# A transformer block on one core: head-innermost Q and K weights, a new order of units and routing, and transfers issued by ScalarE

## The chip, the core and the metric

One Trainium2 chip, of which the kernel uses one core. The core has TensorE (matmul), VectorE, ScalarE and GpSimd for the arithmetic, SyncE for issuing transfers, and 16 DMA engines. The engines run their own instruction streams in program order and meet at semaphores. The metric is the device time of one execution in microseconds (us). Before the change three runs gave 2666.32, 2673.17 and 2679.2 us, a median of 2673.17.

## The reference

Sixteen sequences of 512 tokens go through one block of width 512, 16 heads of 32, all in float32.

```
x = emb_table[ids] * sqrt(128) + posenc           # (16, 512, 128) -> channels first
xc = causal_conv1d(x, conv_w, kernel 3) + conv_b
h = concat(x, softmax_over_rows(x) @ spos0, xc, softmax_over_rows(xc) @ spos1)   # (16, 512, 512)
z = layernorm(h)
q, k, v = z@Wq.T+bq, z@Wk.T+bk, z@Wv.T+bv         # 16 heads of 32
h2 = h + softmax(q k^T / sqrt(32)) v @ Wout.T + bout
y = layernorm(h2)
xf = layernorm(y) * gamma + beta
tile = argmax of sign(xf) . tile signature, over the 8 tiles of the best of 8 clusters
slice = the 8 columns of xf that belong to tile; min and max of the slices per tile, over all tokens
u = clip((slice - min) / (max - min)); cell = int(16 u)
delta = (bases[tile, j, cell] + slopes[tile, j, cell] * (16 u - cell)) * scale[tile]
out = h2 + y, with delta added in the 8 columns of tile
```

The minimum and maximum of a tile run over all 8192 tokens, so the spline values come at the very end.

## The kernel before

Work goes through a software pipeline of batches (one sequence each) and slots. `run_batches` (L153) calls each engine's `batch(b, phase)` for b from -2 to 16; a batch has 16 slots, four for each of four groups of four heads (`SLOTS = G * KT`). In slot t of batch b, group g = t // 4 and key block kt = t % 4, the engines do the group's scores for one block of 128 keys ("S", four matmuls, one for each head, L668), their exponentials on ScalarE (L893), the product of the slot before with V ("PV", L691), and around that whatever the lists of the head of the file put there: "M" steps (score matmuls in the other orientation, whose row maxima VectorE takes, L659 and L1112, for a later group), "SUM" (row sums on TensorE, L701) in slots with kt 1 and 3, and "U" parts of units.

A unit is a piece of TensorE work with its evacuation "E": Q0 to Q3 and K0 to K3 (the projections of the four groups), V0 to V3, ZT0 to ZT3 (transposes of z), OUT0 to OUT3 (output projection), MT0 to MT3 (transpose of a group's shift rows), and the front units EX, CONV, SEL0T, XCT, EXT0, SEL1T and EXT1, which make h of a later batch. `UNITS` says in which slot a unit runs and for which batch relative to b. Units take turns on two PSUM banks in the order of this list (`BANK`), and a unit waits until its bank's last user has been evacuated (`wait_bank`). `order_of_slots` (L111) lays the steps of a slot in one order, which all engines follow: the first M, the four S, PV, SUM and the units' parts interleaved with the remaining M. `E` stands two steps behind the last part of its unit.

Q, K and V are products in three passes of a high and a low part, and Q and K are kept so as well: `to_stack` (L479) copies the halves `qk_hi` and `qk_lo` of one unit from SBUF to a stack of 96 rows of one group of heads. A unit's 128 rows are four heads of 32, so it takes four transfers for the high half, four for the low half and one that copies the high half within the stack, after a wait for the first four. SyncE issues them in program order with everything else: `shift_rows` (L499) puts the negated row maxima, transposed, into two further rows of the stack, whose product with rows of ones subtracts the maximum inside the score matmul; `norm_gather`, `norm_spill` and `norm_spread` (L506 to L516) carry the row sums through VectorE's reciprocal (L1116) and back as a full tile; `spill`, the store of the residual (`BASE_SLOT`) and its reload (`RELOAD_SLOT`) move h through HBM.

The shift of a group is made by VectorE at the start of the slot with kt 3 (L1097, L1099), after the maxima and, in program order, after the reciprocal; MT transposes it in the same slot, ScalarE copies it (L832), and the group's first score in the next slot waits for the rows in the stack (`shift_in`).

The second normalisation and the routing of the batch before run beside this in pairs of row tiles: `ln2` on GpSimd (`LN2_SLOT`), two activations for each tile on ScalarE (`NORM_SLOT`, L860, L864), `affine` on GpSimd, signs on ScalarE, `route` and `pick` on VectorE (L1011, L1047) and `mask_xf` on GpSimd. `xf` has room for one pair. At the end the spline stage reads the tables and GpSimd scatters the deltas (L1359). Setup splits the weights into high and low parts (L770, L940), one instruction for each 128x2048 tile.

## Time and profile before

| what | value |
|---|---|
| median of three runs | 2673.17 us |
| profiled execution | 2669.6 us, span 2667.8 us |
| mean granted TensorE clock | 0.884 |
| TensorE (PE) busy | 2129.6 us, 80% of the span |
| VectorE (DVE) busy | 1461.0 us, 55% |
| GpSimd (POOL) busy | 1304.2 us, 49% |
| ScalarE (ACT) busy | 1106.0 us, 41% |
| HBM traffic | 29 GB/s over the span |

Busy time is the time in which an engine has an instruction under way; register work, waits and the issuing of transfers are not counted. TensorE's matmuls overlap, so a busy TensorE is not at its peak. "Idle before" names the instruction or transfer that released the waiting engine. The clock column of a window is the granted TensorE clock, with 1.00 for 2.4 GHz and 0.50 for 1.2 GHz. SPq rows are SyncE's queue, and their duration is the time of issuing.

### The profile page before, as it was taken

How to read it: one execution, taken by the hardware profiler on the slowest of the kernel's cores; microseconds unless marked ns; L12 is line 12 of the kernel's file. 1: busy time of each engine (PE TensorE's matmuls, PEld its weight loads, DVE VectorE, ACT ScalarE, POOL GpSimd, SP SyncE). 2: the span in 40 equal slices, each digit the busy share in tenths (PEclk: the TensorE clock that was granted, in tenths of full speed). 3: DMA queues.
4: the chain of work that ended last, by engine and by line, in shares of the span. 5: the costliest groups of instructions: out<-in, count | busy, mean ns of one | idle time of the engine just before them, and what ended most of it. 6: DMA issues, size and time to landing. Idle time of an engine off the chain costs nothing.

```text
span 2667.8 us, 35844 instructions
## 1 busy us (share of the span) xinstructions
PE 2129.6 (80%) x9004; PEld 1177.4 (44%) x9004; DVE 1461.0 (55%) x2825; ACT 1106.0 (41%) x2100; POOL 1304.2 (49%) x1604
## 2 busy tenths in 40 slices
PE   4889888888988888888888888888888888895490
PEld 2545444444444444444444454444444444441370
DVE  4445564655655564555555555655565555654580
ACT  3344444544444444444443444444453444342200
POOL 1234454454445454464446454454455454455377
PEclk7989998998988999898989999888999899897555
DMA  3323232323223231323223232323323232221022
GB/s 115 88 65 85 65 86 51 96 61 80 73 65 86 69 85 50 95 69 75 75 69 83 66 87 56 86 68 77 77 68 85 61 89 60 69 57 32 16 2 2
DMA packets 132082, 182.82 MB, mean 69 GB/s; under 512 B 55696, under 2 KB 58640, under 8 KB 127760
## 3 DMA queue, kind: packets, MB, share of 16 engines
q1 hardware_dynamic: 120592, 175.83, 25.5%
q0 software_dynamic: 11264, 4.46, 1.6%
q8 instruction: 83, 1.36, 0.2%
q14 instruction: 143, 1.17, 0.1%
HBM read 43.60 MB, written 34.34 MB: 29 GB/s over the span
## 4 chain that ended last, share of the span: by engine, by line
PE 56%; SPq 12%; issue 9%; DVE 7%; ACT 7%; POOL 5%; DMA 4%; ACTq 0%; DVEq 0%; POOLq 0%
PE ps_u L587 16%; PE ps_u L638 9%; PE ps_m L659 8%; PE ps_t L668 7%; PE ps_v L691 6%; SPq L494 4%; PE ps_s L701 4%; SPq L491 4%; POOL out_h L1359 3%; DMA q_stack<-shift_t 2%; DMA rc<-recip 2%; ACT xf L860 2%; ACT emb L787 1%; PE ps_u L623 1%; PE ps_u L581 1%
## 5 line engine op out<-in xcount | busy, mean ns | idle before, releaser
L893 ACT ACTIVATE prob<-ps_t 128x512 f32<-128x512 f32 x1024 | 587.0, 598 | 976.5 <-PE ps_t L668 942.8
L1112 DVE TENSOR_REDUCE row_max<-ps_m 128x1 f32<-128x512 f32 x1024 | 697.3, 687 | 531.4 <-PE ps_m L659 527.6
L1317 POOL TENSOR_TENSOR prob<-prob 128x512 f32<-128x512 f32 x512 | 640.2, 1277 | 504.9 <-ACT prob L893 250.8
L668 PE MATMUL ps_t<-q_stack,k_stack 98*128 98x512 f32 x1024 | 486.1, 486 | 120.3 <-DMA q_stack<-shift_t 101.3
L659 PE MATMUL ps_m<-k_stack,q_stack 96*128 96x512 f32 x1024 | 499.4, 488 | 46.2 <-DVE row_max L1112 38.1
L638 PE MATMUL ps_u<-wo,attn_t 128*128 128x512 f32 x512 | 290.3, 671 | 89.1 <-DVE z_t_lo L976 67.5
L659 PEld LDWEIGHTS ps_m<-k_stack,q_stack 96*128 96x128 f32 x1024 | 203.2, 198 | 298.6 <-issue 145.5
L668 PEld LDWEIGHTS ps_t<-q_stack,k_stack 98*128 98x128 f32 x1024 | 204.6, 200 | 226.6 <-DMA q_stack<-shift_t 114.3
L691 PE MATMUL ps_v<-prob,v 128*32 128x512 f32 x2048 | 296.0, 651 | 0.0
L638 PEld LDWEIGHTS ps_u<-wo,attn_t 128*128 128x128 f32 x512 | 105.4, 214 | 179.9 <-issue 89.8
L1300 POOL TENSOR_TENSOR xf<-xf,gamma 128x512 f32<-128x512 f32 x64 | 81.5, 1273 | 203.2 <-ACT xf L860 203.2
L701 PE MATMUL ps_s<-prob,ones 128*32 128x512 f32 x1024 | 159.0, 675 | 0.8 <-POOL prob L1317 0.8
L980 DVE SCALAR_TENSOR_TENSOR qk_lo<-ps_u,bqk,qk_hi 128x512 fp32r<-128x512 f32 x128 | 95.5, 746 | 108.4 <-ACT qk_hi L824 108.1
L1359 POOL DMA_INDIRECT out_h<-sel_t,beta x64 | 100.7, 1573 | 68.2 <-DVE sel_t L1223 36.1
L1329 POOL TENSOR_TENSOR back_h<-back_h,bout 128x512 f32<-128x512 f32 x64 | 80.1, 1282 | 108.6 <-DMA back_h<-out_h 100.7
L1308 POOL TENSOR_TENSOR xf<-xf,onehot 128x1024 f32<-128x1024 f32 x32 | 64.5, 2016 | 132.0 <-DVE onehot L1040 131.9
L824 ACT ACTIVATE qk_hi<-ps_u,bqk 128x512 fp32r<-128x512 f32 x128 | 87.6, 685 | 92.8 <-PE ps_u L587 92.8
L587 PE MATMUL ps_u<-wv_hi,z_t_hi 128*128 128x512 f32 x256 | 116.4, 455 | 0.2 <-DVE qk_lo L980 0.2
L587 PE MATMUL ps_u<-z_t_hi,wq_hi 128*128 128x512 f32 x256 | 111.9, 437 | 1.5 <-DVE z_t_lo L976 1.5
L642 PE MATMUL ps_u<-ident,shift 128*32 128x128 f32 x64 | 19.5, 304 | 114.0 <-DVE shift L1099 114.0
L587 PE MATMUL ps_u<-z_t_hi,wk_hi 128*128 128x512 f32 x256 | 107.7, 421 | 1.4 <-DVE qk_lo L980 1.4
L1281 POOL TENSOR_SCALAR scr<-mv 128x2 f32<-128x2 f32 x32 | 7.3, 228 | 205.7 <-DVE mv L991 204.4
(192 smaller groups left out, 3231.1 us busy)
## 6 DMA issues: line engine op xcount, KB each, us to landing
q_stack<-qk_hi SPq DMA_DIRECT2D x256, 64.0 KB, 2.0
q_stack<-qk_lo SPq DMA_DIRECT2D x256, 64.0 KB
q_stack<-q_stack SPq DMA_DIRECT2D x64, 256.0 KB
k_stack<-qk_hi SPq DMA_DIRECT2D x256, 64.0 KB, 2.0
k_stack<-qk_lo SPq DMA_DIRECT2D x256, 64.0 KB, 2.0
k_stack<-k_stack SPq DMA_DIRECT2D x64, 256.0 KB, 3.0
recip<-norm_rows SPq DMA_DIRECT2D x64, 256.0 KB
back_h<-out_h SPq DMA_DIRECT2D x64, 256.0 KB, 3.5
```

Of the source, the lines that this page charges most:

```text
L491: sp.dma_start(stack[0:DH, at, i, :], hi[DH * i:DH * (i + 1), :]).then_inc(stack_hi, 16)
L494: sp.dma_start(stack[low:low + DH, at, i, :], lo[DH * i:DH * (i + 1), :]).then_inc(stack_in, 16)
L587: last = mm(out, lhs(a), rhs(w), start=(c == 0 and a == w), stop=(c == KT - 1 and w == 1))
L638: last = mm(bank, attn_t[:, attn_ring(phase, offset, part), j * P:(j + 1) * P], wo[:, part, :], start=(part == 0), stop=(part == KT - 1))
L659: mm(ps_m[:, s % 2, :], q_stack[0:SCORE_ROWS, at, i, qt * P:(qt + 1) * P], k_stack[0:SCORE_ROWS, at, i, :], start=True, stop=True).then_in ...
L668: mm(ps_t[:, i % 2, :], k_stack[0:SHIFT_ROWS, at, i, kt * P:(kt + 1) * P], q_stack[0:SHIFT_ROWS, at, i, :], start=True, stop=True).then_in ...
L691: last = mm(ps_v[DH * i:DH * (i + 1), :], v[:, kt, DH * hh:DH * (hh + 1)], prob[:, PROB_OF[kt], i, :], start=(kt == 0), stop=(kt == KT - 1))
L701: last = mm(ps_s[DH * i:DH * (i + 1), :], ones[:, 0:DH], prob[:, 2 * pair, i, :], start=(pair == 0), stop=(pair == 1))
L893: a(prob[:, PROB_OF[t % KT], i, :], ps_t[:, i % 2, :], ACT.Exp, scale=float(DH) ** -0.5).then_inc(prob_ready, 1)
L1112: vec.reduce_max(row_max[:, mg % 2, k:k + 1], ps_m[:, k % 2, :], X_AXIS).then_inc(max_ready, 1)
L1317: gp.tensor_tensor(total, total, prob[:, 1, i, :], ALU.add).then_inc(pre_add, 1)
L1359: gp.indirect_dma_start(out=rows8, out_offset=bass.IndirectOffsetOnAxis(ap=place[:, n, r:r + 1], axis=0), in_=delta[:, n, r, :], in_offset ...
```

## The change

Q and K weights and biases are laid out with the head index innermost inside each group. A unit's 128 rows are then 32 dimensions of four heads each, and one transfer of 128 rows is one block of 32 rows and four heads of the stack: `to_stack` issues three transfers (high, high again, low) instead of nine, and no longer waits between them. The layout is made in setup, in 12 pieces in place of three for each of high and low.

Units get other slots: among others ZT0 to ZT3 go from slot 8 to slots 6 and 7, OUT3 from 8 to 11, V1 goes from slot 15 of the batch before to slot 0 and Q2 from slot 1 to slot 15 of the batch before, Q3 shares slot 3 with V3. The M steps are spread 5, 4, 4, 3 over the four slots of a group instead of 5, 6, 5, 0, the first three belonging to a group one further on. MT stands behind the first part of another unit, its E right behind it. Routing is cut into more pieces (`pick` becomes `pick_slices` and `extremes`), each pair of tiles with its own slot and batch, and the pipeline drains over one batch more. back_h is reloaded in slot 2 of the next batch instead of slot 15.

ScalarE issues the two transfers of the shift rows itself, after waiting for its own copy, and so it does the gather of the sums in the slot with kt 1; SyncE no longer issues them.

```diff
 UNITS = [
+    [("V1", 0)],
+    [("K2", 0)],
     [("V2", 0)],
-    [("Q2", 0)],
-    [("K2", 0)],
-    [("MT1", 0), ("V3", 0)],
-    [("Q3", 0)],
+    [("V3", 0), ("MT1", 0), ("Q3", 0)],
+    [("K3", 0)],
     [("OUT0", -1)],
-    [("K3", 0), ("OUT1", -1)],
-    [("MT2", 0), ("OUT2", -1)],
-    [("ZT0", 1), ("ZT1", 1), ("ZT2", 1), ("ZT3", 1), ("OUT3", -1)],
-    [("Q0", 1), ("EX", 2)],
-    [("K0", 1), ("CONV", 2)],
-    [("MT3", 0), ("SEL0T", 2), ("XCT", 2)],
+    [("ZT0", 1), ("OUT1", -1), ("ZT1", 1)],
+    [("ZT2", 1), ("MT2", 0), ("OUT2", -1), ("ZT3", 1)],
+    [("Q0", 1)],
+    [("EX", 2), ("K0", 1)],
+    [("CONV", 2)],
+    [("OUT3", -1), ("MT3", 0), ("SEL0T", 2), ("XCT", 2)],
     [("Q1", 1), ("EXT0", 2)],
     [("K1", 1)],
     [("SEL1T", 2), ("V0", 1)],
-    [("MT0", 1), ("V1", 1), ("EXT1", 2)],
+    [("Q2", 1), ("MT0", 1), ("EXT1", 2)],
 ]
 ORDER = [u for slot in UNITS for u in slot]
 BANK = {name: k % 2 for k, (name, _) in enumerate(ORDER)}
 PARTS = {"Q": KT, "K": KT, "V": KT, "O": KT, "C": 3}
 
 
-MAX_STEPS = [[(1, s) for s in range(0, 5)], [(1, s) for s in range(5, 11)], [(1, s) for s in range(11, 16)], []]
+MAX_STEPS = [[(1, s) for s in range(3, 8)], [(1, s) for s in range(8, 12)], [(1, s) for s in range(12, 16)],
+             [(2, s) for s in range(0, 3)]]
...
-LN2_SLOT = [7, 11]
-NORM_SLOT = [8, 8, 13, 13]
-BASE_SLOT = [9, 9, 14, 14]
-AFFINE_SLOT = [9, 9, 13, 13]
-SIGN_SLOT = [10, 10, 15, 15]
-ROUTE_SLOT = [(11, -1), (0, -2)]
-MASK_SLOT = [(11, -1), (1, -2)]
-PICK_SLOT = [(12, -1), (2, -2)]
-RELOAD_SLOT = 15
-BOUT_SLOT = 1
+LN2_SLOT = [(7, -1), (15, -1)]
+NORM_SLOT = [(8, -1), (0, -2)]
+BASE_SLOT = [(9, -1), (1, -2)]
+AFFINE_SLOT = [(9, -1), (1, -2)]
+SIGN_SLOT = [(10, -1), (2, -2)]
+ROUTE_SLOT = [(11, -1), (3, -2)]
+MASK_SLOT = [(13, -1), (4, -2)]
+SLICE_SLOT = [(14, -1), (5, -2)]
+EXTREME_SLOT = [(1, -2), (9, -2)]
+RELOAD_SLOT = 2
+BOUT_SLOT = 3
 
 IDS_SLOT = 0
-GATHER_SLOT = 3
-EMBED_SLOT = 5
+GATHER_SLOT = 5
+EMBED_SLOT = 8
 SEL_NORM_SLOT = [11, 13]
-STATS_SLOT = [15, 1]
-LN1_SLOT = 3
-Z_SLOT = [5, 6]
+STATS_SLOT = [15, 0]
+LN1_SLOT = 1
+Z_SLOT = [3, 4]
...
-        parts = [("U", name, off, p) for name, off in UNITS[t] for p in range(PARTS.get(name[0], 1))]
+        parts = [("U", name, off, p) for name, off in UNITS[t] if name[:2] != "MT" for p in range(PARTS.get(name[0], 1))]
         rest = interleave([("M", *m) for m in MAX_STEPS[t % KT][1:]], parts)
         first = [("M", *m) for m in MAX_STEPS[t % KT][:1]]
+        shifts = [("U", name, off, 0) for name, off in UNITS[t] if name[:2] == "MT"]
+        rest = rest[:1] + shifts + rest[1:]
...
-                at = min(k + 2, len(steps))
+                at = min(k + (1 if unit[0][:2] == "MT" else 2), len(steps))
...
-    for b in range(B - 2, B + 1):
+    for b in range(B - 2, B + 2):
...
+        def heads_outer(row):
+            return row.rearrange("p (j i d) -> p j d i", j=G, i=HG)
+
+        def heads_inner(row):
+            return row.rearrange("p (j d i) -> p j d i", j=G, i=HG)
...
-                for i in range(HG):
-                    sp.dma_start(stack[0:DH, at, i, :], hi[DH * i:DH * (i + 1), :]).then_inc(stack_hi, 16)
+                sp.dma_start(stack[0:DH, at, :, :], hi).then_inc(stack_in, 16)
+                sp.dma_start(stack[again:again + DH, at, :, :], hi).then_inc(stack_in, 16)
                 sp.wait_ge(qk_lo_ready, k + 1)
-                for i in range(HG):
-                    sp.dma_start(stack[low:low + DH, at, i, :], lo[DH * i:DH * (i + 1), :]).then_inc(stack_in, 16)
-                sp.wait_ge(stack_hi, 64 * (k + 1))
-                apart(sp, sync_carrier)
-                sp.dma_start(stack[again:again + DH, at, :, :], stack[0:DH, at, :, :]).then_inc(stack_in, 16)
-
-            def shift_rows(n, g, at):
-                sp.wait_ge(shift_t_ready, n * G + g + 1)
-                for part in range(2):
-                    row = SCORE_ROWS + part
-                    sp.dma_start(q_stack[row:row + 1, at, :, :].bitcast(F32).rearrange("o i (q c) -> o (i q) c", c=P),
-                                 shift_t[part * 16:part * 16 + 16, :].bitcast(F32)).then_inc(shift_in, 16)
-
-            def norm_gather(n, g):
-                sp.wait_ge(sum_ready, G * n + g + 1)
-                sp.dma_start(rc[:, 0, :], recip[0:P:DH, :].rearrange("i (m c) -> i m c", c=16)).then_inc(rc_in, 16)
...
-                    if t == RELOAD_SLOT and present(b):
-                        sp.wait_ge(spilled, 64 * (b + 1))
+                    if t == RELOAD_SLOT and present(b - 1):
+                        sp.wait_ge(spilled, 64 * b)
                         apart(sp, sync_carrier)
-                        wait(sp, base_out, 64 * b)
+                        wait(sp, base_out, 64 * (b - 1))
                         apart(sp, sync_carrier)
                         for r in range(R):
-                            sp.dma_start(back_h[:, r, :], out_rows[b, r]).then_inc(back_in, 16)
+                            sp.dma_start(back_h[:, r, :], out_rows[b - 1, r]).then_inc(back_in, 16)
...
-                    a(dst[0][:, :, :], src, ACT.Copy).then_inc(weight_hi, 1)
+                    for c in range(KT):
+                        last = a(heads_inner(dst[0][:, c, :]) if dst is not wv else dst[0][:, c, :],
+                                 heads_outer(src[:, c, :]) if dst is not wv else src[:, c, :], ACT.Copy)
+                    last.then_inc(weight_hi, 1)
...
+                    act.wait_ge(shift_t_ready, G * n + j + 1)
+                    for part in range(2):
+                        row = SCORE_ROWS + part
+                        act.dma_start(q_stack[row:row + 1, ring(phase, offset, j), :, :].bitcast(F32).rearrange("o i (q c) -> o (i q) c", c=P),
+                                      shift_t[part * 16:part * 16 + 16, :].bitcast(F32)).then_inc(shift_in, 16)
...
+                act.wait_ge(sum_ready, G * n + g + 1)
+                act.dma_start(rc[:, 0, :], recip[0:P:DH, :].rearrange("i (m c) -> i m c", c=16)).then_inc(rc_in, 16)
...
-                        if kt == 2 and step[0] == "M" and maxima == 5 and present(an):
+                        if kt == 2 and step[0] == "M" and maxima == 4 and present(an):
...
+                    for pair, (slot, off) in enumerate(MASK_SLOT):
+                        if t == slot and present(b + off):
+                            mask_xf(b + off, pair)
```

`wait` counts of the stack semaphores change with the number of transfers (80 to 48 for a unit pair), and NORM, SIGN, BASE, AFFINE and LN2 loops read the new pair lists.

## Rows read from the trace of the kernel before

**Rows 1.** Windows: stretch, length, busy PE, PEld, DVE, ACT, POOL, clock, DMA share, GB/s.

```profile
302.00:2242.00 1940.00, 1635.31 (x7050) 892.70 (x7051) 1101.03 (x2147) 882.83 (x1690) 973.60 (x1245) 0.92 0.29 74
...
2421.70:2502.90 81.20, 21.93 (x53) 8.01 (x53) 42.20 (x83) 11.63 (x17) 35.36 (x57) 0.66 0.07 24
```

**Rows 2.** Waits of TensorE: total us, times, longest.

```profile
PE ps_u L642 <- DVE shift L1099: 114.0, 63, 4.7
PE ps_t L668 <- DMA q_stack<-shift_t: 101.3, 30, 4.7
PE ps_u L638 <- DVE z_t_lo L976: 67.5, 14, 4.9
PE ps_m L659 <- DVE row_max L1112: 38.1, 23, 2.7
```

**Rows 3.** Windows: one batch, then its stretches at the lower clock.

```profile
1197.70:1348.20 150.50, 126.68 (x543) 69.26 (x543) 84.53 (x166) 68.06 (x130) 75.03 (x97) 0.91 0.29 74
1197.70:1202.30 4.60, 4.60 (x6) 2.15 (x7) 3.31 (x4) 0.00 (x0) 1.48 (x2) 0.50 0.09 33
...
1304.80:1308.00 3.20, 3.20 (x12) 0.89 (x12) 0.69 (x1) 1.19 (x2) 0.89 (x1) 0.50 0.20 74
```

**Rows 4.** Timeline of SyncE's queue: start, duration, instruction, count.

```profile
1220.57 2.43 SPq L491 DMA_DIRECT2D k_stack<-qk_hi  x4
1223.05 2.50 SPq L494 DMA_DIRECT2D k_stack<-qk_lo  x4
1225.75 0.51 SPq L497 DMA_DIRECT2D k_stack<-k_stack  x1
...
1227.67 1.33 SPq L503 DMA_DIRECT2D q_stack<-shift_t  x2
...
1258.90 0.79 SPq L508 DMA_DIRECT2D rc<-recip  x1
```

**Rows 5.** Timelines of ScalarE and VectorE, with the wait before each in brackets.

```profile
1223.67 0.27 ACT L832 ACTIVATE shift_t<-ps_u 32x128 fp32r<-32x128 f32 x1 [1.22 <-PE ps_u L642]
...
1261.71 0.25 DVE L1116 RECIPROCAL rc<-rc 128x16 f32<-128x16 f32 x1 [5.26 <-DMA rc<-recip]
```

**Rows 6.** Timeline of TensorE in the same batch.

```profile
1212.73 1.06 PE L691 MATMUL ps_v<-prob,v 128*32 128x512 f32 x8
...
1214.07 0.39 PE L587 MATMUL ps_u<-z_t_hi,wk_lo 128*128 128x512 f32 x1
1214.29 0.40 PE L587 MATMUL ps_u<-z_t_lo,wk_hi 128*128 128x512 f32 x1
...
1230.33 0.79 PE L668 MATMUL ps_t<-q_stack,k_stack 98*128 98x512 f32 x1 [4.16 <-DMA q_stack<-shift_t]
...
1289.95 0.50 PE L659 MATMUL ps_m<-k_stack,q_stack 96*128 96x512 f32 x1 [2.29 <-DVE row_max L1112]
```

**Rows 7.** Groups of instructions: busy us, mean ns, idle before.

```profile
L893 ACT ACTIVATE prob<-ps_t 128x512 f32<-128x512 f32 x1024 | 587.0, 598 | 976.5 <-PE ps_t L668 942.8 <-POOL prob L1317 25.3 <-issue 6.6
...
L1112 DVE TENSOR_REDUCE row_max<-ps_m 128x1 f32<-128x512 f32 x1024 | 697.3, 687 | 531.4 <-PE ps_m L659 527.6
...
L980 DVE SCALAR_TENSOR_TENSOR qk_lo<-ps_u,bqk,qk_hi 128x512 fp32r<-128x512 f32 x128 | 95.5, 746 | 108.4 <-ACT qk_hi L824 108.1
...
L864 ACT ACTIVATE back_h<-back_h,coef 128x512 f32<-128x512 f32 x64 | 52.1, 814 | 2.1
...
L1359 POOL DMA_INDIRECT out_h<-sel_t,beta x64 | 100.7, 1573 | 68.2 <-DVE sel_t L1223 36.1 <-issue 32.1
...
L940 DVE TENSOR_TENSOR wq_lo<-prob,wq_hi 128x2048 fp32r<-128x2048 f32 x1 | 2.3, 2281 | 0.0
```

**Rows 8.** DMA issues: count, KB each, median us from issue to landing.

```profile
k_stack<-k_stack SPq DMA_DIRECT2D x64, 256.0 KB, 3.0
...
out_h<-back_h SPq DMA_DIRECT2D x64, 256.0 KB, 2.0
...
wo<-in_WoT SPq DMA_DIRECT2D x1, 1024.0 KB, 12.2
```

106 lines of the change are left out of this document (58 added, 48 removed).

## Prediction

> **What bounds the kernel now.** I read the busy times by stretch first [rows 1]. The 13 batches from 302 to 2242 us take 1940 us, 149.2 us each. TensorE is busy for 1635.3 us of them, VectorE for 1101.0, GpSimd for 973.6, ScalarE for 882.8. TensorE is the nearest to full, but it stands still for 304.7 us, 23.4 us a batch, so what it waits for decides. After the last score matmul at 2421.7 us come 81.2 us of drain, and then the spline stage, which the change does not touch.
>
> TensorE's waits [rows 2] have three large causes: the transpose of the shift rows (unit MT) waits for VectorE's shift, 114.0 us; a group's first score matmul waits for the shift rows' transfer, 101.3 us; OUT3 waits for z_t_lo, 67.5 us, since the four ZT units and OUT3 share two banks in one slot. Row maxima follow with 38.1 us.
>
> Third, windows with the granted clock [rows 3]. In the batch from 1197.7 to 1348.2 us TensorE idles for 23.8 us, and five stretches run at 0.50, the 1.2 GHz level: 4.6, 5.8, 4.8, 2.8 and 3.2 us (first and last shown), each behind one of the five longest waits of that batch, of which the shortest is 2.29 us [rows 6]. Half of 21.2 us, 10.6 us a batch, goes to the lower level. Net of waits and slow clock the batch is 150.5 - 23.8 - 10.6 = 116.1 us.
>
> Fourth, SyncE's queue [rows 4] beside ScalarE and VectorE [rows 5]. Each Q or K unit is nine transfers: 2.43 + 2.50 + 0.51 us of issue. At 1223.67 us ScalarE copies the shift rows in 0.27 us, but SyncE is inside the nine transfers of K0 and issues the rows only at 1227.67: 3.7 us in the queue, then 1.33 us of issue, and TensorE starts at 1230.33 [rows 6]. The gather of the sums is issued at 1258.90, also late, and VectorE stands 5.26 us at its reciprocal [rows 5] with the shift queued behind it: that is the longest kind of MT wait.
>
> **The change, part by part.** The sum is made against the profiled execution: 2669.6 us, its span 2667.8 and 1.8 around it, 0.13% under the median of 2673.17.
>
> *Gather on ScalarE.* It is issued in slot kt=1, right after the copy of the sums, and no longer from SyncE's queue in slot kt=2. VectorE needs it most of a slot later, so waits like the 5.26 us go. Late next is VectorE's own work ahead of the shift. MT now stands one score, one maximum, PV and one unit part (three records) after the last maximum of the group: 0.23 + 0.23 + 1.06 + 0.7 = 2.2 us [rows 6]; VectorE needs 0.69 for that maximum [rows 7], 0.25 for the reciprocal [rows 5] and as an estimate 0.5 for two small shift instructions. Of 114.0 us I keep 5: -109.
>
> *Shift rows on ScalarE.* From MT about 0.4 us to the copy (estimate: two spacings), 0.27 for it, then issue; from first issue to the score matmul it took 1230.33 - 1227.67 = 2.7 us. That is 3.4 us. TensorE has left in the slot, at its shortest (slot 11): two scores and two maxima 0.9, sums 1.06 like PV, three OUT parts of two records 1.4, two transposes some 0.7: 4.1 us. Covered, with 0.7 us to spare; if ScalarE comes 2 us late, 1.3 us a group show. Of 101.3 I keep 5: -96.
>
> The Trainium skill speaks against this part: "DMA: Bandwidth & Descriptors", section "Issuing engines are not separate DMA queues", says that transfers started from any engine share the same 16 DMA engines, and that starting them from another engine only saves the starting time on the sequencer, which is usually small beside the transfer. By that rule 1.33 us a group would be saved; the trace has 3.7 us more in the queue ahead of it. What the rule gives is rival three.
>
> *What the issue costs ScalarE.* The trace of before shows no transfer issued from ScalarE. From below: 0.51 us, the cheapest on SyncE [rows 4]; from above: 1.57 us, GpSimd's indirect issue [rows 7]. I take 0.66, SyncE's own for these rows, the nearest. Each group then holds ScalarE for three issues and two waits for its own copies, some 2.5 us. Queued behind are the third and fourth exponentials, 0.60 us each [rows 7]; TensorE needs the third by the next slot's first score, 4.1 us on, so this is mostly covered: +10. At 1.57 us it would be 2.7 us a group more, a third of it uncovered: +60.
>
> *Nine transfers become three.* SyncE's 5.4 us a unit become some 3 x 0.55, and the second copy of hi no longer waits for a landing. A transfer is now 256 KB, from 128 rows into 32 partitions. Bounds: 2.0 us for 256 KB to HBM and 12.2 us, the slowest weight load of 1 MB; nearest is the stack's own 256 KB copy, 3.0 us [rows 8], which I take. Maxima now start a slot earlier (slots 3, 11, 15). Tightest is K0: from its last matmul 0.25 + 0.60 (ScalarE) + 0.2 + 0.75 (VectorE [rows 7]) + 0.6 issue + 3.0 = 5.4 us. Slot 10 between is 14 records x 0.23 + 1.06 = 4.3 us, with the score ahead 4.5: 0.7 us late on average with some lag: +10.
>
> *ZT spread over slots 6 and 7.* ScalarE's four normalising activations, 0.81 us each [rows 7], no longer stand among the ZT copies, and OUT1 and OUT2 lie between as cover. -62 of 67.5; ZT3 into Q0 stays tight.
>
> *New orders.* Slot 3 puts Q3 behind V3 on the same bank. There ScalarE has, after the third exponential, the fourth, two z tiles at 0.81 like the normalising ones and V3's copy at 0.60, while TensorE has two V3 parts, 1.4 us, after the fourth score. Walked through from MT, V3's copy ends at 5.7 us and V3 at 4.0: 1.7 us x 16 = +27. In slot 8 ScalarE carries the four normalising activations, 3.2 us, ahead of Q0, and K0 shares Q0's bank: 0.8 us, +13.
> Maxima per slot go from 5, 6, 5, 0 to 5, 4, 4, 3. VectorE has 84.7 us a batch [rows 1]; without 64 maxima at 0.69 that is 40.7, or 2.5 a slot. If slots 5 and 6 (slices, OUT, ZT) carry 1.5 times that and slot 11 (route, OUT3, selection) three times, they need 13.1 and 9.6 us, against 11.5 and 6.6 of TensorE. I leave the 38.1 us of waits for maxima as they are: 0, bounds -38 and +70.
>
> *Clock.* With waits of 2.3 us rare, of 10.6 x 15.5 batches = 164 us I keep 30: -134.
>
> *Ends.* Weight halves in 12 pieces in place of 3: VectorE's 2.28 us for 2048 columns [rows 7] become 4 x 0.69, and ScalarE's likewise: +3 (bounds 0, and +14 if strided access doubles it). In the drain the reload of back_h moves behind the store of batch 14's last pair: activations 3.2, store 2.0, reload some 3, and bout's additions, partly beside the normalising of the last group. Bounds 0 and 25; I take 12.
>
> Sum: -109 - 96 - 62 - 134 + 10 + 10 + 27 + 13 + 3 + 12 = -326, and -10 for shorter waits of the ZT units among themselves: -336. 2669.6 - 336 = 2333.6; I say 2335.
>
> **Rivals.** 0.5% is 13 us, about what a measurement of this kernel can tell from no change.
> 1. *As summed*, 2335. Own range: every wait gone and none new, 34 x 15.5 = 527 off and 15 on, 2158; new waits doubled (+60) and a third of the clock loss kept (+52), 2447.
> 2. *VectorE becomes the bound* in slots 5, 6 and 11: 1.5 + 2.8 us of lag reach TensorE through the maxima and one wait passes 2.3 us, with a slow stretch of 4.8: 6.7 x 15.5 = 104, 2439. For: the slot sums above. Against: 84.7 us in a batch of 127 leave room to catch up.
> 3. *Only issue time is saved* on the shift rows: (4.16 - 1.33)/4.16 of 101.3 stay, 69 in place of 5, and two slow stretches, (5.8 + 3.2)/2 x 15.5 = 70: 2469. This is what the rule cited above would do. Against: the queue in [rows 4].
> 4. *Waits go and none replaces them*: 2165 to 2200. Against: in-order queues, each at half load or more.
> 5. *Slower: the head-innermost transfer lands late.* 128 rows gathered into 32 partitions may land slowly, and at three places a batch maxima start one slot after K. From about 8 us of landing on it eats the gain; at 11 us the waits are 2.5 + 11 - 4.5 = 9.0 and twice 7.4 (slots 3 and 15, 6.1 us of cover), with three slow stretches 7.2: 31 x 15.5 = 480 on, less 10 counted, 2805. For: no row shows this shape. Against: equal bytes land in 2.0 to 3.0 us [rows 8].
> 6. *The gain is taken back* by ScalarE, whose waits for its own copies push back exponentials in every slot: 2650 to 2690. Against: it is busy 45% of the time [rows 1].
>
> **How the numbers follow.** Chances: 0.55 for 1, 0.20 for 2, 0.04 for 3, 0.11 for 4, 0.05 for 5, 0.05 for 6 (0.01 of it faster, 0.01 slower). Faster 0.91, same 0.03, slower 0.06. The range takes in 1 to 4 and the bounds of the unknown costs: 2165 to 2520; 5, 6 and the tails are left out, under 2 in 10.
>
> **What would show it.** Right: MT's wait for the shift and the scores' wait for the shift rows under 1 us a group; no wait of OUT3 for z_t_lo; a granted clock near 0.97 and a batch near 127 us; ScalarE's issues near 0.66 us. New waits where named: Q3 on V3's copy, K0 on Q0, slot 11's first maximum on the K stack. Wrong: waits over 2.3 us with 0.50 behind them in most batches, or landings over 5 us.

## The result and the profile after

The change made the kernel faster, by a third of what was forecast: 2561.74 us median of 4 runs (2561.13 to 2567.0) against 2676.18 of 4 runs of before, a ratio of 0.958 with a 95% interval from 0.9545 to 0.9614. Forecast were 2335 us, in a range that ended at 2520. The profiled execution took 2561.13 us, its span 2559.3.

TensorE's waits after the change answer to [rows 2] (total us, times, longest):

```profile
PE ps_m L651 <- DMA k_stack<-qk_lo: 84.1, 35, 6.2
PE ps_u L573 <- DVE emb L958: 48.6, 16, 10.8
PE ps_m L718 <- DVE tile_min L1095: 38.6, 1, 38.6
PE ps_m L651 <- DVE row_max L1136: 36.5, 40, 2.9
PE ps_u L573 <- DVE back_h L997: 31.3, 13, 2.5
PE ps_m L651 <- issue: 24.1, 9, 4.7
PE ps_u L615 <- DVE qk_lo L992: 21.9, 15, 1.5
PE ps_u L579 <- ACT v L823: 21.1, 16, 1.4
...
PE ps_u L634 <- DVE shift L1123: 12.6, 15, 1.2
...
PE ps_t L660 <- DMA q_stack<-shift_t: 2.6, 1, 2.6
```

The three waits that the change aimed at are gone or small: MT's for the shift 114.0 to 12.6, the scores' for the shift rows 101.3 to 2.6, OUT3's for z_t_lo from 67.5 to none. Others stand in their place, the first of them the maxima's wait for the K stack.

Windows, with the columns of [rows 1]: 13 steady batches after the change.

```profile
300.00:2140.00 1840.00, 1591.50 (x7049) 859.01 (x7048) 1225.18 (x2137) 885.74 (x1691) 982.76 (x1247) 0.96 0.44 78
```

They take 141.5 us each, 7.7 less than in [rows 1]; forecast were some 22 less. TensorE's idle time fell by 56.2 us (304.7 to 248.5), its busy time, the same work at a better clock, by 43.8. VectorE is busy for 124 us more, and the DMA engines' share rose from 0.29 to 0.44 at nearly the same GB/s.

The pages' queues and transfers say whose share that is. The queue of SyncE's transfers before (packets, MB, share of the 16 engines):

```profile
q1 hardware_dynamic: 120592, 175.83, 25.5%
```

And after the change, with the transfers behind it (count, KB each, us to landing):

```profile
q1 hardware_dynamic: 108048, 174.20, 37.7%
...
k_stack<-qk_hi SPq DMA_DIRECT2D x128, 256.0 KB, 5.5
...
k_stack<-qk_lo SPq DMA_DIRECT2D x64, 256.0 KB, 6.8
...
back_h<-out_h SPq DMA_DIRECT2D x64, 256.0 KB, 6.6
```

The bytes are the same within 1%, the time of the packets rose by half. A stack transfer lands after 5.5 to 6.8 us where the stack's own copy took 3.0 [rows 8]. SyncE's queue for one K unit and the first maximum that needs it, as in [rows 4] and [rows 6]:

```profile
1242.55 0.62 SPq L501 DMA_DIRECT2D k_stack<-qk_hi  x1
1243.22 0.59 SPq L502 DMA_DIRECT2D k_stack<-qk_hi  x1
1243.85 0.61 SPq L504 DMA_DIRECT2D k_stack<-qk_lo  x1
...
1251.43 0.79 PE L651 MATMUL ps_m<-k_stack,q_stack 96*128 96x512 f32 x1 [3.67 <-DMA k_stack<-qk_lo]
```

From the first issue to the score matmul of that maximum it is 8.9 us. Issuing fell from 5.4 to 1.9 us, and the landing took back all of it: nine transfers needed about 5.4 and 3.0 = 8.4 us.

What did change is what covers these 8 us. Before, K0's first issue stood at 1220.57 [rows 4], and its first maximum ran at

```profile
1230.93 0.63 PE L659 MATMUL ps_m<-k_stack,q_stack 96*128 96x512 f32 x1
```

That is 10.4 us, and 4.16 us of them were the wait of a score for the shift rows [rows 6]. This score stands directly ahead of the maximum: in a slot's order the first score comes first, then the first maximum. With that wait gone some 6 us are left, less than the landing. The distance in slots hardly changed: by the lists, one slot lies between unit and first maximum for K0 and K2 before and after, K3 has two in place of one, and only K1 loses one of its two.

By the trace after the change, each of the waits of 84.1 us, and of the 24.1 us put down to issue at the same line, stands ahead of the first maximum of a group: 46 us at K2, 35 at K0, 27 at K1 and none at K3. The K stack costs 108 us of waiting in all.

In a window of 5 us behind the issue of a Q stack, the DMA engines are full (1.06) at a rate of 128 GB/s. Just after it, when the stores to HBM that were issued behind the stack have their turn, they move 380 at the same share:

```profile
1160.00:1165.00 5.00, 4.43 (x24) 2.40 (x21) 4.93 (x6) 2.67 (x4) 5.00 (x5) 1.00 1.06 128
1165.50:1167.00 1.50, 1.07 (x5) 0.54 (x3) 1.43 (x6) 0.62 (x2) 0.12 (x1) 1.00 1.02 380
```

### The profile page after: what moved, and what is told of

Its sections match the earlier page's. It is cut to its first block, busy times and chain, and to the rows that moved or that the text cites. A ratio compares the mean times of both kernels' runs of the same rounds, so it can differ in the third digit from the quotient of the medians.

```text
span 2559.3 us, 34873 instructions
## 1 busy us (share of the span) xinstructions
PE 2082.8 (81%) x9004; PEld 1144.2 (45%) x9004; DVE 1607.0 (63%) x2834; ACT 1112.1 (43%) x2109; POOL 1314.7 (51%) x1604
## 3 DMA queue, kind: packets, MB, share of 16 engines
q1 hardware_dynamic: 108048, 174.20, 37.7%
## 4 chain that ended last, share of the span: by engine, by line
PE 56%; DVE 12%; issue 10%; DMA 10%; ACT 6%; POOL 4%; SPq 1%; ACTq 1%; DVEq 0%; POOLq 0%
PE ps_u L579 15%; DMA k_stack<-qk_lo 9%; PE ps_v L683 8%; PE ps_m L651 8%; PE ps_u L630 7%; PE ps_t L660 7%; PE ps_s L693 4%; POOL out_h L1379 2%; PE ps_u L573 2%; PE ps_u L615 1%; ACT qk_hi L819 1%; DVE row_max L1136 1%; ACT emb L782 1%; DVE qk_lo L992 1%; DVE key L1092 1%
## 5 line engine op out<-in xcount | busy, mean ns | idle before, releaser
L651 PE MATMUL ps_m<-k_stack,q_stack 96*128 96x512 f32 x1024 | 474.6, 464 | 145.2 <-DMA k_stack<-qk_lo 84.1
L660 PE MATMUL ps_t<-q_stack,k_stack 98*128 98x512 f32 x1024 | 484.6, 474 | 25.4 <-issue 12.4
L630 PE MATMUL ps_u<-wo,attn_t 128*128 128x512 f32 x512 | 260.0, 612 | 16.4 <-DVE attn_t L1146 13.7
L693 PE MATMUL ps_s<-prob,ones 128*32 128x512 f32 x1024 | 149.6, 644 | 2.6 <-POOL prob L1337 2.6
L630 PEld LDWEIGHTS ps_u<-wo,attn_t 128*128 128x128 f32 x512 | 94.8, 193 | 116.2 <-issue 93.6
L579 PE MATMUL ps_u<-z_t_hi,wq_hi 128*128 128x512 f32 x256 | 111.5, 436 | 22.9 <-ACT v L823 21.1
L579 PE MATMUL ps_u<-z_t_hi,wk_hi 128*128 128x512 f32 x256 | 112.9, 441 | 0.4 <-DVE qk_lo L992 0.4
L579 PE MATMUL ps_u<-wv_hi,z_t_hi 128*128 128x512 f32 x256 | 111.2, 434 | 0.7 <-DVE qk_lo L992 0.7
L579 PE MATMUL ps_u<-z_t_hi,wq_lo 128*128 128x512 f32 x256 | 104.8, 410 | 0.0
L579 PE MATMUL ps_u<-wv_hi,z_t_lo 128*128 128x512 f32 x256 | 104.8, 409 | 0.0
L579 PE MATMUL ps_u<-wv_lo,z_t_hi 128*128 128x512 f32 x256 | 103.9, 406 | 0.0
```

Of the source, the lines that this page charges most:

```text
L579: last = mm(out, lhs(a), rhs(w), start=(c == 0 and a == w), stop=(c == KT - 1 and w == 1))
L630: last = mm(bank, attn_t[:, attn_ring(phase, offset, part), j * P:(j + 1) * P], wo[:, part, :], start=(part == 0), stop=(part == KT - 1))
L651: mm(ps_m[:, s % 2, :], q_stack[0:SCORE_ROWS, at, i, qt * P:(qt + 1) * P], k_stack[0:SCORE_ROWS, at, i, :], start=True, stop=True).then_in ...
L660: mm(ps_t[:, i % 2, :], k_stack[0:SHIFT_ROWS, at, i, kt * P:(kt + 1) * P], q_stack[0:SHIFT_ROWS, at, i, :], start=True, stop=True).then_in ...
L693: last = mm(ps_s[DH * i:DH * (i + 1), :], ones[:, 0:DH], prob[:, 2 * pair, i, :], start=(pair == 0), stop=(pair == 1))
```

## The experiments

Each row of the ledger is a median, with its ratio to the runs of before on the same chip and the 95% interval. Differences in us below are taken between these medians; the runs of before have medians from 2669 to 2676 us on the different chips, so between kernels measured on different chips a few us mean nothing.

| kernel | us | ratio |
|---|---|---|
| after | 2561.74 | 0.958 [0.9545, 0.9614] |
| e1, after with nine transfers | 2595.35 | 0.9703 [0.9672, 0.9734] |
| e2, second high transfer from ScalarE | 2575.83 | 0.9638 [0.9613, 0.9662] |
| e3, second high transfer left out | 2467.12 | 0.9239 [0.9215, 0.9263] |
| e4, before with ScalarE's issue | 2572.77 | 0.9624 [0.9595, 0.9653] |
| e5, Q2 and V1 back | 2563.59 | 0.9594 [0.9563, 0.9625] |
| e6, embedding a slot earlier | 2562.43 | 0.9585 [0.9562, 0.9608] |
| e7, maxima a slot later behind K | 2485.30 | 0.9315 [0.9286, 0.9343] |
| e9, before with three transfers | 2640.97 | 0.9885 [0.9858, 0.9912] |
| e10, e7 and e6 | 2491.31 | 0.9335 [0.9316, 0.9355] |
| e11, e7 and extremes moved | 2438.76 | 0.9143 [0.9114, 0.9172] |
| e13, e11 and e6 | 2429.04 | 0.9096 [0.9073, 0.9118] |
| e12, e13 and e5 | 2414.28 | 0.9058 [0.9028, 0.9087] |
| e15, after with interleaved rows | 2453.16 | 0.9187 [0.916, 0.9213] |
| e17, e15 with e5, e6, extremes | 2417.74 | 0.9053 [0.9029, 0.9077] |
| e16, e12 with interleaved rows | 2394.29 | 0.8973 [0.8952, 0.8994] |

**Which part brought the gain: e4, e9, e1.**

e4, on the kernel before; SyncE's calls of `shift_rows` and `norm_gather` go away:

```diff
                     a(shift_t[:, :], bank[0:2 * HG * KT, 0:P], ACT.Copy).then_inc(shift_t_ready, 1)
+                    act.wait_ge(shift_t_ready, G * n + j + 1)
+                    for part in range(2):
+                        row = SCORE_ROWS + part
+                        act.dma_start(q_stack[row:row + 1, ring(phase, offset, j), :, :].bitcast(F32).rearrange("o i (q c) -> o (i q) c", c=P),
+                                      shift_t[part * 16:part * 16 + 16, :].bitcast(F32)).then_inc(shift_in, 16)
...
                 a(recip[:, :], ps_s[:, :], ACT.Copy).then_inc(sum_ready, 1)
+                act.wait_ge(sum_ready, G * n + g + 1)
+                act.dma_start(rc[:, 0, :], recip[0:P:DH, :].rearrange("i (m c) -> i m c", c=16)).then_inc(rc_in, 16)
```

> The kernel before with one part of the change alone: ScalarE issues the shift rows and the gather, with the old slots and nine transfers. As the prediction had it: the scores' wait for the shift rows goes from 101 us to under 10, the 5 us waits at the reciprocal go, with their slow clock, 2420 to 2480 us unless the K stack comes late behind it. Rival: the K stack, whose lateness the shift rows' wait covered, now shows (over 80 us of waits of the maxima for it), 2520 to 2600 us.

Measured 0.9624: this edit alone is worth about 97 us, nearly the whole net gain. The scores' wait for the shift rows fell from 101.3 to 11.0 us and MT's from 114.0 to 53.6. OUT3's wait for z_t_lo is untouched. And a K-stack wait appears here, with the old slots and nine transfers, since the waits ahead of it no longer hide it. It falls on K0 and K2, some 2.3 us each in a batch:

```profile
PE ps_u L623 <- DVE z_t_lo L968: 67.5, 14, 4.9
PE ps_m L644 <- DMA k_stack<-k_stack: 62.3, 25, 7.2
PE ps_u L627 <- DVE shift L1091: 53.6, 52, 3.0
```

e9, on the kernel before: weights head-innermost and three transfers, SyncE issues everything.

```diff
-                for i in range(HG):
-                    sp.dma_start(stack[0:DH, at, i, :], hi[DH * i:DH * (i + 1), :]).then_inc(stack_hi, 16)
+                sp.dma_start(stack[0:DH, at, :, :], hi).then_inc(stack_in, 16)
+                sp.dma_start(stack[again:again + DH, at, :, :], hi).then_inc(stack_in, 16)
...
-                sp.dma_start(stack[again:again + DH, at, :, :], stack[0:DH, at, :, :]).then_inc(stack_in, 16)
```

> The kernel before with one part of the change alone: head-innermost Q and K weights and three transfers for each unit, with the shift rows and the gather still issued by SyncE. SyncE's queue gets shorter by 4 us a unit, so the shift rows and the gather are issued earlier: their waits fall by half or more (from 101 and 114 us); against it the full DMA engines hold up the small transfers. Theory (landing, not issue, is the price of a unit): faster by 30 to 90 us, 2580 to 2640 us. Rival (issue time was the price, as the prediction had it): 2500 us or less.

Measured 0.9885, about 31 us. The waits did not halve as expected: the shift rows are still waited for, 93.0 us, and the shift, 104.0. Freeing SyncE's queue does not free the rows: behind the stack transfers they land in 3.6 us in place of 1.9. With these waits still standing ahead of the maxima, the 6.8 us landing itself shows in only one wait of 6.2 us.

e1, on the changed kernel: the reverse of e9's edit, weights and biases included.

```diff
-                sp.dma_start(stack[0:DH, at, :, :], hi).then_inc(stack_in, 16)
-                sp.dma_start(stack[again:again + DH, at, :, :], hi).then_inc(stack_in, 16)
+                for i in range(HG):
+                    sp.dma_start(stack[0:DH, at, i, :], hi[DH * i:DH * (i + 1), :]).then_inc(stack_hi, 16)
```

> The changed kernel with the old layout and the nine transfers of a Q or K unit, all else as changed. Theory A (a unit's 768 KB go into blocks of 32 partitions at some 125 GB/s whatever the form, so that the landing and not SyncE's issue sets when a stack is there): first issue to last landing stays near 8 us, TensorE's wait for the K stack between 70 and 130 us in all, time within 1.5% of the changed kernel (2540 to 2600 us). Rival B (the new form, 128 rows into 32 partitions, is slower by the byte than the old one): the wait for the K stack falls under 30 us and the time to 2500 us or below.

Measured 0.9703: the three transfers give 34 us. The K stack's wait is 98.7 us with nine, 84.1 with three, so nine would not have met these maxima either. And the form matters to the engines: the same packets and all but the same bytes as after the change take a third less of them:

```profile
q1 hardware_dynamic: 108048, 174.24, 25.2%
```

**Why the transfers land late: e2, e3, e14, e15.**

e2: the second high transfer goes through ScalarE's queue, issued behind its own high part.

```diff
-                sp.dma_start(stack[again:again + DH, at, :, :], hi).then_inc(stack_in, 16)
...
+                    act.wait_ge(qk_hi_ready, 8 * n + 2 * j + which + 1)
+                    again = DH if which else 2 * DH
+                    act.dma_start((q_stack, k_stack)[which][again:again + DH, ring(phase, offset, j), :, :].bitcast(F32),
+                                  qk_part[0][:, which, :].bitcast(F32)).then_inc((q_stack_in, k_stack_in)[which], 16)
```

> The changed kernel with the second transfer of the high half issued by ScalarE, on its own queue, right after its copy. Theory A1 (the limit is that of one block of 32 partitions, and one queue works through one block after the other): two blocks fill at once, the low half lands 1.5 to 2.5 us earlier, the wait for the K stack falls from 84 to 40 us or less, and the time to 2480 to 2530 us. Rival A2 (the 16 engines are full with these packets in any order): low half lands as before, wait 70 us or more, time within 20 us of 2561 or later by ScalarE's 0.6 us a unit.

0.9638, 14 us slower than the changed kernel. The transfer lands after 6.3 us from ScalarE and the low half after 7.3; the K stack's wait is 84.5 us. Which queue it comes from does not shorten the landing.

e3: that transfer is left out; its rows hold zeros.

```diff
-                sp.dma_start(stack[again:again + DH, at, :, :], hi).then_inc(stack_in, 16)
...
+            vec.memset(q_stack[2 * DH:3 * DH, :, :, :].bitcast(F32), 0.0)
+            vec.memset(k_stack[DH:2 * DH, :, :, :].bitcast(F32), 0.0)
```

> The changed kernel without the second transfer of the high half: two of the three products inside a score are left out (the rows are zero), all instructions of TensorE stay. Theory A (bytes at a limited rate): the low half lands in about 4.5 us in place of 6.8, the wait for the K stack falls under 25 us, time 2470 to 2510 us. Rival C (a fixed cost of each transfer, or VectorE's longer routing, holds the batch): landing over 6 us, or landing shorter and the time above 2540 us.

The low half lands after 5.2 us, the wait falls to 18.6 us and the time to 0.9239: one transfer of 256 KB less in each unit is 95 us.

e14: seven bursts of 1536 KB, each by itself and each once, behind the last store of the changed kernel. There is one run of it, and its time is not asked.

```diff
+            burst(0, [(qs[r:r + DH, at, :, :], part) for r, at in blocks])
+            burst(1, [(w[1][o:P:4, :, :].bitcast(F32), part) for w, o in spread])
+            burst(2, [(w[1][:, c, :].bitcast(F32), part) for w, c in tall])
+            burst(3, [(ks[r:r + DH, at, :, :], qs[r:r + DH, at, :, :]) for r, at in blocks])
+            burst(4, [(w[1][:, c, :].bitcast(F32), qs[r:r + DH, at, :, :]) for (w, c), (r, at) in zip(tall, blocks)])
+            burst(5, [(ks[r + h:r + h + 16, at, :, :], part[4 * h:4 * h + 64, :]) for r, at in blocks for h in (0, 16)], 192)
+            burst(6, [(qs[r:r + DH, at, i, :], part[DH * i:DH * (i + 1), :]) for r, at in blocks for i in range(HG)], 384)
```

> The changed kernel with seven bursts of transfers added on SyncE's queue behind its last store, while GpSimd scatters the deltas. Each burst moves 1536 KB from SBUF to SBUF into buffers that are no longer used, and SyncE waits for all of a burst before the next, so the distance of two bursts' first issues is the time of one. (0) the stack's own form: 128 rows of 2 KB into 32 adjacent partitions, 6 transfers; (1) the same 128 rows into 32 partitions that lie four apart; (2) 128 rows into 128 partitions; (3) 32 partitions of a stack into 32 of the other, 8 KB each; (4) 32 partitions into 128; (5) 64 rows into 16 adjacent partitions, 12 transfers; (6) 32 rows into 32 partitions, 24 transfers of 64 KB, as before the change. Theory P (the 32 adjacent partitions of the destination take only so much): burst 0 at about 128 GB/s, 12 us and 2 for landing; burst 5 twice that, 24 us; bursts 1, 2 and 4 much shorter, 5 to 8 us, where the six issues of 0.62 us begin to bound; burst 3 as burst 0. Theory O (four rows one behind the other into one partition are what is slow): bursts 0, 1 and 5 alike at 14 us, bursts 2 and 4 at 5 to 8 us. Theory S (SBUF to SBUF is slow as such, since each byte is read and written there): all of 0 to 5 at 12 to 14 us. By each theory burst 6 is bound by its issues, 24 x 0.61 = 15 us, with a DMA share below that of burst 0. The time of the kernel itself is not asked.

SyncE's queue (start, time of issuing): the distance of the first issues is the time of a burst.

```profile
2393.88 3.87 SPq L580 DMA_DIRECT2D q_stack<-qk_hi  x6
2408.09 2.49 SPq L580 DMA_DIRECT2D z_t_lo<-qk_hi  x4
...
2413.97 2.44 SPq L580 DMA_DIRECT2D z_t_lo<-qk_hi  x4
...
2421.64 4.97 SPq L580 DMA_DIRECT2D k_stack<-q_stack  x6
2430.96 4.21 SPq L580 DMA_DIRECT2D z_t_lo<-q_stack  x4
...
2441.66 7.73 SPq L580 DMA_DIRECT2D k_stack<-qk_hi  x12
2455.62 15.25 SPq L580 DMA_DIRECT2D q_stack<-qk_hi  x24
```

Burst 0, the stack's own form, takes 14.2 us. Burst 1 moves the same rows in the same order into 32 partitions that lie four apart, and takes 5.9. Burst 2, into 128 partitions, takes 7.7. So SBUF to SBUF is not slow as such (theory S falls), nor is it the four rows in a row into one partition (theory O falls, burst 1 has them too): between bursts 0 and 1 it is where the 32 partitions of the destination lie. Theory P's own figures hold only in part. Copying between two stacks takes 9.3 us, not 14, and 16 adjacent partitions take 14.0, not 24; 32 partitions into 128 take 10.7, not 5 to 8. So the rate does not simply follow the number of adjacent partitions.

Burst 6, the old form, is bound by its issues as expected. It fills the same 32 adjacent partitions as burst 0, and the engines are far from full (windows inside bursts 0 and 6):

```profile
2396.00:2406.00 10.00, 0.00 (x0) 0.00 (x0) 7.53 (x20) 0.00 (x0) 2.06 (x1) 0.50 1.07 129
...
2457.00:2470.00 13.00, 13.00 (x44) 11.28 (x43) 9.48 (x26) 0.00 (x0) 9.57 (x7) 0.50 0.58 106
```

The old form thus paid in issuing what the new one pays in landing. Whether its packets are shorter by their form or because they come more slowly, no run separates.

The Trainium skill states the rule: "SBUF — State Buffer", section "Door 1: The DMA port swizzle (why [64,N] ≈ [32,N])", has four neighbouring partitions on one port and partitions 0 to 31 on 8 of the 16. Bursts 0 and 1 agree in direction; at the 218 GB/s that the page works out for 8 ports burst 0 would take, as an estimate, 7.2 us and the landing, and it took 14.2. A count of ports does not tell burst 3 from burst 0 either.

e15 then takes this cause away inside the changed kernel: each 32-row block takes every third of the stack's 96 rows, in Q and K alike.

```diff
-                again, low = (DH, 2 * DH) if which else (2 * DH, DH)
+                again, low = (1, 2) if which else (2, 1)
...
-                sp.dma_start(stack[0:DH, at, :, :], hi).then_inc(stack_in, 16)
-                sp.dma_start(stack[again:again + DH, at, :, :], hi).then_inc(stack_in, 16)
+                sp.dma_start(stack[0:SCORE_ROWS:3, at, :, :], hi).then_inc(stack_in, 16)
+                sp.dma_start(stack[again:SCORE_ROWS:3, at, :, :], hi).then_inc(stack_in, 16)
...
-                sp.dma_start(stack[low:low + DH, at, :, :], lo).then_inc(stack_in, 16)
+                sp.dma_start(stack[low:SCORE_ROWS:3, at, :, :], lo).then_inc(stack_in, 16)
```

> The changed kernel with the rows of a stack interleaved: the three 32-row blocks (high, high again, low) take every third partition of 0 to 95 instead of 32 adjacent ones each, so that a transfer's 32 partitions lie three apart; the rows' pairing in the product is the same. If the narrow destination sets the landing (the burst into partitions four apart took 5.9 us against 14.2 for adjacent ones), the low half lands in 3 to 4 us instead of 6.8, the share of the queue falls from 37.7% toward 25%, TensorE's wait for the K stack from 84 us to under 25, and the time to 2460 to 2490, near that of the kernel without the second high transfer (2467). Rival, partitions three apart still meet in the same places, or the landing comes from the rest of the traffic: 5.5 us and more, wait over 60, 2540 to 2565.

Faster than expected: 0.9187, 109 us below the changed kernel. Its K-stack wait, its queue 1 and one K unit with its first maximum:

```profile
PE ps_m L651 <- DMA k_stack<-qk_lo: 9.6, 14, 3.6
```

```profile
q1 hardware_dynamic: 108048, 174.20, 25.5%
...
back_h<-out_h SPq DMA_DIRECT2D x64, 256.0 KB, 4.0
```

```profile
1190.60 0.62 SPq L501 DMA_DIRECT2D k_stack<-qk_hi  x1
...
1191.90 0.61 SPq L504 DMA_DIRECT2D k_stack<-qk_lo  x1
...
1196.20 0.50 PE L651 MATMUL ps_m<-k_stack,q_stack 96*128 96x512 f32 x1 [0.39 <-DMA k_stack<-qk_lo]
```

The same packets and bytes need a third less of the DMA engines; from first issue to the score it is 5.6 us in place of 8.9, which the slot between nearly covers. Other transfers that stood behind the stack's gain too: the reload of back_h lands after 4.0 us in place of 6.6.

**The other waits: e5, e6, e7, e10 to e13.**

e5:

```diff
-    [("V1", 0)],
+    [("Q2", 0)],
...
-    [("Q2", 1), ("MT0", 1), ("EXT1", 2)],
+    [("V1", 1), ("MT0", 1), ("EXT1", 2)],
```

> The changed kernel with two units traded back: Q2 in slot 0 and V1 in slot 15 of the batch before, as before the change. Theory: EXT1 no longer waits for Q2's low half on its bank (21.9 us), and the three DMAs of Q2 no longer fill the 16 DMA engines at the turn of the loop, where TensorE shows 36.5 us of waits put down to issue, most of them once in three batches: these waits go, with the slow clock behind the 4 us ones, 2500 to 2530 us. Rival: the turn of the loop costs its instruction fetch whatever the DMA engines do; then only EXT1's wait goes, and Q2 in slot 0 delays K2 and the maxima of slot 3: within 15 us of 2561.

No gain. EXT1's wait for Q2's low half went, with 8.2 us for V1's copy in its place, and the K stack's rose to 92.7 us. Of the waits put down to issue, the ones at the maxima (25.4 us) are no matter of the loop's turn; at the turn 9.0 us stayed of 12.4, so Q2's transfers do not cause most of them.

e6:

```diff
-EMBED_SLOT = 8
+EMBED_SLOT = 7
```

> The changed kernel with VectorE's embedding of a later batch in slot 7 instead of slot 8, where it stands behind Q0's low half, which waits for ScalarE's four normalising activations. Theory (program order on VectorE, not the transfer of the rows, makes EX wait 2.8 us): EX's wait for emb falls from 48.6 us to 15 us or less; time 30 to 55 us less, 2505 to 2530 us. Rival: K0 comes earlier, but its stack lands no earlier beside full DMA engines, and the wait for the K stack takes back what EX gave: 2545 us or more.

No gain. EX's wait fell from 48.6 to 10.9 us, the row maxima's rose from 36.5 to 56.3 and the scores' for the exponentials to 22.7.

e7: no maxima of the group two ahead; every first maximum comes a slot later, with two or three slots between its K unit and it.

```diff
-MAX_STEPS = [[(1, s) for s in range(3, 8)], [(1, s) for s in range(8, 12)], [(1, s) for s in range(12, 16)],
-             [(2, s) for s in range(0, 3)]]
+MAX_STEPS = [[(1, s) for s in range(0, 6)], [(1, s) for s in range(6, 11)], [(1, s) for s in range(11, 16)], []]
```

> The changed kernel with maxima 6, 5, 5, 0 over the four slots and none for a group two ahead, so that a stack has a slot more before it is read. Theory (the landing is late against the lead of one slot): the wait for the K stack falls from 84 us to under 15 us, with its slow clock 110 to 140 us less, minus what VectorE loses to six and five maxima in a slot: 2450 to 2500 us. Rival: VectorE, which works 63% of the span in the changed kernel, becomes late with more maxima in three slots, waits for maxima and for the shift rise by over 60 us: 2530 us or more.

0.9315. The K stack's wait is gone but for one of 4.5 us, while the landing is still 6.8 us: a longer lead hides it. What comes up is VectorE: the row maxima are waited for 71.7 us.

e10 has the edits of e7 and e6.

> Maxima a slot later (6, 5, 5, 0) and the embedding in slot 7. Theory: in the changed kernel the gain of the earlier embedding went into the wait for the K stack; with the stack's lead that wait is gone, so EX's 30 us and the slow clock behind them now show: 2430 to 2465 us. Rival: VectorE, not the stack, takes it back (waits for maxima over 90 us): 2475 us or more.

0.9335, no better than e7: EX's 44.6 us became 10.8, the maxima's 71.7 became 94.5.

e11 has e7's edit and moves the extremes:

```diff
-EXTREME_SLOT = [(1, -2), (9, -2)]
+EXTREME_SLOT = [(15, -1), (7, -2)]
```

> Maxima a slot later, and the eight small VectorE instructions of extremes moved from slots 1 and 9, where GpSimd multiplies and adds 512-wide rows beside them, to slots 15 and 7, where GpSimd has only the small instructions of the second normalisation. Theory (VectorE's 64-wide two-operand instructions stretch from 0.3 to 0.6 us because GpSimd works in SBUF at the same time): their mean falls to 0.4 us or less, VectorE's busy time by 50 us or more, waits for maxima from 72 to under 55 us, 2455 to 2475 us. Rival (they are long wherever they stand, or VectorE's length is off the path): time within 10 us of 2485.

0.9143, 46 us below e7, and more than was expected. VectorE's groups of the extremes in e7 (busy us, mean ns):

```profile
L1094 DVE TENSOR_TENSOR tile_min<-tile_min,key 128x64 f32<-128x64 f32 x64 | 41.7, 651 | 1.2
...
L1091 DVE SCALAR_TENSOR_TENSOR key<-onehot,tok_ext,tile_score 128x64 f32<-128x64 f32 x64 | 36.2, 566 | 0.7
```

and in e11:

```profile
L1091 DVE SCALAR_TENSOR_TENSOR key<-onehot,tok_ext,tile_score 128x64 f32<-128x64 f32 x64 | 17.8, 278 | 0.7
L1094 DVE TENSOR_TENSOR tile_min<-tile_min,key 128x64 f32<-128x64 f32 x64 | 16.5, 257 | 2.2
```

These two groups take less than half as long in the other slots. The other two of the four go from 648 to 443 ns and from 402 to 391. VectorE's busy time falls by only 23 us where 50 were expected (1618.3 to 1595.1), since the mask of the slices (tile_score<-onehot) now takes 19 us more; the wait for the row maxima falls from 71.7 to 48.7. How much of the 46 us comes from the shorter instructions, and how much from having the same work in other slots, this run does not separate.

e13 has the edits of e11 and e6.

> As e12, but Q2 and V1 as in the changed kernel. If EXT1's wait for Q2's low half is on the path once the K stack is not, this is 15 to 30 us slower than e12; if not, the same within 10 us.

0.9096: now that the maxima have room, the earlier embedding brings 10 us, where it had brought none.

e12 has those of e13 and e5.

> Maxima a slot later, embedding in slot 7, extremes in slots 15 and 7, Q2 and V1 traded back. Sum of the theories: 2485 less 35 (EX), 20 (maxima) and 25 (EXT1's wait for Q2): 2390 to 2440 us. Rival: VectorE and GpSimd keep the batch, 2450 us or more.

0.9058: with the K stack out of the way the exchange of Q2 and V1 brings 15 us. The largest waits left in the batches are 48.7 us for row maxima and 31.1 for V's copy.

e16 has the edits of e12 and e15, e17 the same without e7's. The two expectations swap the names of the spreads: it is the change's own spread that has three maxima two groups ahead, and e7's that has none.

> The best kernel so far (maxima two groups ahead, embedding one slot earlier, extremes in slots 15 and 7, Q2 and V1 exchanged; 2414) with the stack's rows interleaved by three as well. There the K stack is no longer waited for, so a faster landing can only help what stands behind it in the DMA engines (the reload of back_h at 6.6 us): theory 2395 to 2415, no wait larger than before. Rival: the wider destination disturbs something else and it is slower, over 2425.

0.8973, the fastest kernel of the study: 20 us below e12. Where nothing waits for the K stack the faster landing still helps a little.

> As the kernel before it in this call, but with the change's own spread of the maxima (5, 4, 4, 3, one group ahead). If the landing was all that was wrong with that spread, the K stack's wait stays under 25 us and the even spread pays: 2380 to 2415. Rival: one slot of lead is too short even at 3 to 4 us of landing, wait over 30 us, and the longer lead is better: 2425 to 2460.

0.9053, 23 us slower than with the longer lead: its K-stack wait is only 15.7 us, so the short lead now costs little, but the even spread does not pay.

## Why the prediction was wrong

The step that failed is **Nine transfers become three**, where the landing was taken as 3.0 us from the stack's own copy [rows 8]. It measured 6.8 us for the low half, the prediction's own sign of being wrong (over 5 us), and the maxima waited 84.1 us for the K stack, 108 with the waits put down to issue, where +10 was charged. The +10 is 0.7 us at one place a batch, K0. The wait came at three: about 3 us at K2, which has the least cover (6.1 us, as rival 5 had it), 1.8 at K0 and 1.5 at K1. Cover was not what was taken too large: from K0's last matmul to the point where TensorE was ready it measured 6.8 us, forecast 4.5.

Rival 5 had the mechanism, but began at about 8 us, where the whole gain would be eaten; what 4 to 8 us would cost stood in no case. The bounds (2.0 and 12.2 us) held the value; the choice of the row failed. The copy's row is the burst-3 form, the new transfer is the burst-0 form, 9.3 against 14.2 us for the same bytes. And in [rows 4] each copy was issued at the end of some 5 us of issuing, not right behind two others of its size, so nothing there showed how full the engines would be with three at once. With this one cause removed (e15) the time is 2453 us, within the range that was given, 109 of the 227 us that were missing.

Point by point, in us over the run:

- Gather and MT: forecast 5 left of 114.0, measured 12.6. Right.
- Shift rows on ScalarE: forecast 5 of 101.3, measured 2.6. Right. Rival 3, only the time of issuing saved, is out: e4 has 11.0 left, not 69; what weighed was the place in SyncE's queue, in issuing and, by e9, in landing. The Trainium skill's rule on this ("DMA: Bandwidth & Descriptors", section "Issuing engines are not separate DMA queues") agrees as far as the DMA engines go: e2 found them no emptier with a third of the stack transfers on ScalarE's queue (26.5% and 11.4% for the two queues, 37.7% and 0.5% in the changed kernel).
- What the issue costs ScalarE: the two transfers of the shift rows take 1.18 us together and the gather 0.61; forecast 0.66 for one. The scores' wait for exponentials fell from 18.9 to 10.5. Right, and rival 6 is out.
- ZT spread: the wait for z_t_lo went as forecast, 67.5 to none. Not seen: EX and OUT share banks anew, and TensorE waits 31.3 us for back_h, VectorE's addition of OUT, ahead of a ZT unit.
- Q3 behind V3: forecast +27, measured 21.1. Right.
- K0 and Q0 behind the normalising activations: forecast +13 on K0. It fell on EX, which stands ahead of K0: 48.6 us against 10.9 before. ScalarE runs four activations before Q0's high part, and VectorE's embedding stands in order behind Q0's low part:

```profile
1157.34 0.67 ACT L819 ACTIVATE qk_hi<-ps_u,bqk 128x512 fp32r<-128x512 f32 x1
...
1158.04 0.75 DVE L992 SCALAR_TENSOR_TENSOR qk_lo<-ps_u,bqk,qk_hi 128x512 fp32r<-128x512 f32 x1 [2.52 <-ACT qk_hi L819]
1158.71 0.80 DVE L958 SCALAR_TENSOR_TENSOR emb<-emb,posenc 128x512 f32<-128x512 f32 x1
...
1159.57 0.66 PE L573 MATMUL ps_u<-ident,emb 128*128 128x128 f32 x4 [2.78 <-DVE emb L958]
```

- Maxima: forecast no change, measured 38.1 to 36.5, but probably for a reason that was not in the sum: TensorE was held back elsewhere. As soon as the K stack stops holding it (e7), rival 2 shows: 71.7 us. VectorE's busy time rose from 1461.0 to 1607.0 us; the sum had it constant.
- Clock: forecast -134 us, by the same sum some 112 in 13 batches. TensorE's busy time in these fell by 43.8, with the clock at 0.96 where 0.97 was named. The new waits kept slow stretches alive; behind the wait of 3.67 us shown above the granted clock is 0.50, the 1.2 GHz level:

```profile
1251.40:1256.40 5.00, 4.97 (x15) 2.01 (x15) 4.00 (x6) 0.60 (x1) 2.72 (x3) 0.50 0.34 118
```

- Ends: the first score matmul comes 15 us later (100.8 to 115.9), forecast 3; the drain after the last one is 82 us where it was 80, forecast 12 more.
- Not in the sum: EXT1 on the bank behind Q2, 21.9 us; and "issue" waits, 36.5 us. Of these the 24.1 stand where the K stack is waited for and go with the interleaved rows (1.6 in e15). The other 12.4 are three stalls of 4.1 us at the loop's turn, one in three batches, and e15 still has 10.9; what they are stays open.

By the runs, then: ScalarE's issue -97 (e4); the new slots with nine transfers 23 us back (e1 against e4); three transfers -34. Beyond them, the interleaved rows -109 (e15), the embedding, extremes and Q2 moved -35 (e17), the longer lead -23 (e16). That is 167 of the 227 us. The rest no run isolates; the largest waits that e16 still has in the batches are 42.8 us for the row maxima, 31.1 for V's copy and 25.5 for OUT on the banks.

## What to carry to other kernels

Before transfers are merged, ask how long the data takes from the first issue to the last landing, not how many issues go away: here 5.4 us of issuing turned into as many of landing. Ask also what covers that time today: here it was a wait that the same change took away. A landing is read from a row of the same form (rows, partitions and neighbours on the queue); where there is none, one burst at the end of a kernel measures it. And of several fixes the second may be worth nothing until the first is in: the earlier embedding and the exchange of Q2 and V1 brought nothing on the changed kernel, 10 and 15 us once the K stack and the maxima had room.
